# A second score pass with the keys on partitions, in a two-layer transformer kernel on eight cores

## The chip, the cores and the metric

The kernel runs on all 8 cores of one Trainium2 chip, in two dies of four cores. Each core has its own tensor engine (PE), vector engine (DVE), scalar engine (ACT), GpSimd (POOL) and DMA queues. The cores do not talk to each other. The metric is device time in microseconds of the slowest core.

## The reference, cut to what matters

`x` and `ctx_1024` are 32 batches of 64 tokens with 128 features. Layer L0 runs self attention, cross attention over `ctx_1024` and a mixture of experts; layer L1 runs causal self attention, cross attention with a learned temperature, and a quantised convolutional feed-forward.

```
x = x + _L0_attn_ref(_layernorm(x), ...)      # 16 heads of 8, softmax over 64 keys
x = x + _L0_xattn_ref(_layernorm(x), ctx_1024, ctx_1024, ...)
x = x + _L0_ffn_ref(_layernorm(x), ...)       # top 2 of 8 experts; a mean over all tokens weighs each
x = x + _L1_attn_ref(_layernorm(x), ...)
x = x + _L1_xattn_ref(_layernorm(x), ctx_1024, ctx_1024, ...)
x = x + _L1_ffn_ref(_layernorm(x), ...)

# inside both L0 attentions
scores = einsum('bhqd,bhkd->bhqk', q, k) / sqrt(8)
out = einsum('bhqk,bhkd->bhqd', softmax(scores, axis=-1), v)
```

The routing of the expert layer needs a mean over all tokens of all batches. So every core computes both L0 attentions for all 32 batches, and from there on only its own 4 batches.

## The kernel before, in words

A core keeps `x` in SBUF as 16 tiles of 128 tokens. An **item** is a pair of tiles (4 batches, 256 tokens) in one of the two L0 attentions. Items 0 to 7 are the self attention (weights `A`), items 8 to 15 the cross attention (weights `B`). A software pipeline runs over steps `i` from -3 to 19. In each step every engine runs a fixed list of jobs for several items; the lists are the functions `pipe_pe`, `pipe_act`, `pipe_dve` and `pipe_pool`, and semaphores order the engines among each other. Each engine runs its own list strictly in order.

One item goes this way. DVE computes the layernorm statistics, POOL the reciprocal root (line 291), DVE applies them (L298). PE transposes the tokens (L1478), ACT copies them to `xT`, PE projects keys and queries (L1494, L1495) and values (L1513). ACT writes `kT` and `qT`, and POOL writes `kx`, four copies of the keys, each with the rows of all but one head of a group set to zero (L1771). The 16 heads form 4 groups of 4 heads, and a group has 32 rows. A score matmul (L1527) takes 32 rows of queries of one batch as weights (64 columns) and 256 columns of `kx`. It puts the scores of 4 heads with the **queries** on 64 partitions of a PSUM bank. A group has 512 score columns.

Per group, DVE takes the row maximum (L1351) and subtracts it (L1359), ACT exponentiates (L1683), PE transposes the 4 blocks of 128 x 128 probabilities (L1538), ACT copies them back to SBUF (L1690), and PE multiplies them with the values (L1554), which stand as weights of 32 columns with a column of ones for the sum. The result comes out transposed, so ACT copies it (L1707) and PE transposes it back (L1565). DVE divides by the sum (L1369, L1375) and adds to `x` (L1388).

Items of the cross attention also get an output projection (`pipe_headsT` L1574, `pipe_out` L1582) and, one or two steps later, the normalisation and the router of the expert layer (L1592, L1602, logits on DVE L1405). In the last steps the experts' hidden layer for the core's own tokens is mixed in (`pe_hidden`, `act_hidden`, `dve_hidden`), and DVE ranks the experts tile by tile (`dve_choose`). After the pipeline come the routing totals, the expert output, and the three parts of L1 on the core's own tokens.

Of the kernel before, what the change touches and what calls it, by code (L numbers as in the profile page):

```python
# [17 lines left out]
P = 128  # L18
# [13 lines left out]
CHOSEN_TILES = (0, TILES - 8, TILES - 6, TILES)  # L32
# [13 lines left out]
          ("A_bq", 1), ("A_bk", 1), ("A_bv", D), ("gamma", 1), ("beta", 1)],  # L46
# [40 lines left out]
def build(nc, x_in, ctx_in, packs_in, out):  # L87

    at, width = offsets()
    with ExitStack() as ctx:  # L90
# [31 lines left out]
        def w(name, rows=P):  # L122
# [7 lines left out]
        xn = sb("xn", [P, 2, D])  # L130
# [7 lines left out]
        minus_half = sb("minus_half", [P, 2, 1])  # L138

        xT2 = sb("xT2", [P, 2, TOK])  # L140
        xT = xT2[:, 0, :]
        context = sb("context", [P, B * S])
        cT = context[:, 0:TOK]
        qT2 = sb("qT2", [P, 2, TOK])
        qT = qT2[:, 0, :]
        kT = sb("kT", [P, TOK])
        querybias = sb("querybias", [P, G])
        qx = sb("qx", [P, G, TOK])
        kx2 = sb("kx2", [P, 2, HG, TOK])
        kx = kx2[:, 0, :, :]  # L150
# [3 lines left out]
        vwide = sb("vwide", [P, 2, PB, H // 2, SLOT])  # L154
        headsum_T = sb("headsum_T", [P, 2, TOK])
# [3 lines left out]
        cnorm = named({"stats": sb("cstats", [P, 2, 6]), "mv": sb("cmv", [P, 2, 2]), "vareps": sb("cvareps", [P, 2, 1]),  # L159
                       "rstd": sb("crstd", [P, 2, 1]), "xn": sb("cxn", [P, 2, D])})  # L160
# [4 lines left out]
        probsT = sb("probsT", [P, 2, 4, P])  # L165

# [33 lines left out]
        silu = shifted[:].rearrange("p g (t n) -> p (g t) n", n=TOK)  # L200
# [26 lines left out]
        hs = sb("hs", [P, 2, HID])  # L227
        hr = sb("hr", [P, 2, HID])
# [7 lines left out]
        psS = [ctx.enter_context(nc.psum_tensor(f"psS{i}", [P, 512], F32)) for i in range(2)]  # L236
        psT = [ctx.enter_context(nc.psum_tensor(f"psT{i}", [P, 512], F32)) for i in range(2)]
# [5 lines left out]
        hiddenbank = [psS[0], psS[1], psQ, psT[0], psT[1]]  # L243
        maskbank = [psQ[:, 0:TOK], psQ[:, TOK:2 * TOK], psT[1][:, 0:TOK], psT[1][:, TOK:2 * TOK]]
# [8 lines left out]
        init = sems("init", "half round ones values late")  # L253
        ident = w("ident")

# [258 lines left out]
        def bias_transposes_pe(pe):  # L514

            pe.wait_ge(d.biasT.sem, d.biasT.at(1))
            for n in range(2):
                nc.tensor.transpose(psV[:, n * P:(n + 1) * P], biasT[:, n, :], ident)
# [98 lines left out]
        def pe_context(pe):  # L617
# [4 lines left out]
            for b in range(PB):  # L622
                for half in range(2):
                    r = slice(64 * half, 64 * half + 64)
                    last = nc.tensor.matmul(psT[1][r, b * 64:b * 64 + 64], cT[:, b * S:(b + 1) * S], w("E_wv")[:, r], start=True, stop=True)
# [1391 lines left out]
```

## Time and profile before

| | us |
|---|---|
| median of 3 runs | 288.37 (287.08 to 300.01) |
| the profiled execution's own time | 289.15 |
| its span on the slowest core (core 5) | 287.4 |
| spans of the 8 cores | 282.8 to 287.4 |
| PE busy | 248.5 (86%) |
| DVE busy | 207.8 (72%) |
| ACT busy | 163.4 (57%) |
| POOL busy | 78.5 (27%) |

The profiled execution took 289.15 us, of which 287.4 us lie between the first and the last instruction of the slowest core. A busy PE is not a PE at its peak: matmuls are pipelined, so the time of one part of a step is read from the start of its first row to the start of the next part's first row. Each fp32 matmul shows as two records. `PEclk` is the clock that PE was granted, in parts of full speed; 1.00 is 2.4 GHz and 0.50 is 1.2 GHz.

### The profile page before, as it was taken

How to read it: one execution, taken by the hardware profiler on the slowest of the kernel's cores; microseconds unless marked ns; L12 is line 12 of the kernel's file. 1: busy time of each engine (PE TensorE's matmuls, PEld its weight loads, DVE VectorE, ACT ScalarE, POOL GpSimd, SP SyncE). 2: the span in 40 equal slices, each digit the busy share in tenths (PEclk: the TensorE clock that was granted, in tenths of full speed). 3: DMA queues.
4: the chain of work that ended last, by engine and by line, in shares of the span. 5: the costliest groups of instructions: out<-in, count | busy, mean ns of one | idle time of the engine just before them, and what ended most of it. 6: DMA issues, size and time to landing. Idle time of an engine off the chain costs nothing.

```text
span 287.4 us, 7728 instructions; the slowest of 8 cores (282.8 to 287.4 us)
## 1 busy us (share of the span) xinstructions
PE 248.5 (86%) x3048; PEld 179.8 (63%) x3048; DVE 207.8 (72%) x569; ACT 163.4 (57%) x326; POOL 78.5 (27%) x90
## 2 busy tenths in 40 slices
PE   7278999999999999999999999899689977869992
PEld 4144676666667666767677677788567754648541
DVE  4438479889889998989999878867475732953535
ACT  2134586676668667767867767457235723862032
POOL 2341323341343234234414300015244101520000
PEclk9855799999999999999999999999689997995898
DMA  7999300000000000000000000000000000000000
GB/s 134 302 336 345 132 2 3 2 2 0 2 3 3 2 1 2 3 2 2 3 0 3 2 2 2 0 5 2 0 0 2 2 0 0 2 0 2 1 0 18
DMA packets 1619, 9.56 MB, mean 33 GB/s; under 512 B 176, under 2 KB 560, under 8 KB 1072
## 3 DMA queue, kind: packets, MB, share of 16 engines
q1 hardware_dynamic: 1584, 9.07, 10.3%
q8 instruction: 24, 0.39, 0.6%
q14 instruction: 11, 0.09, 0.1%
HBM read 8.94 MB, written 0.13 MB: 32 GB/s over the span
## 4 chain that ended last, share of the span: by engine, by line
PE 66%; DVE 13%; issue 8%; ACT 7%; DMA 3%; POOL 1%; POOLq 0%; SPq 0%; ACTq 0%; DVEq 0%
PE psT L1538 12%; PE psT L1554 12%; PE psS L1527 8%; ACT probsT L1690 4%; PE psK L1494 4%; PE psV L1513 4%; PE psQ L1527 4%; DMA x<-x_tiles 3%; PE psK L1495 3%; PE psO L1565 2%; PE psS L1014 2%; DVE xn L298 2%; PE psS L567 2%; PE psV L918 1%; PE psK L1478 1%
## 5 line engine op out<-in xcount | busy, mean ns | idle before, releaser
L1690 ACT ACTIVATE probsT<-psT 128x512 f32<-128x512 f32 x64 | 38.2, 597 | 30.2 <-PE psT L1538 30.1
L1554 PEld LDWEIGHTS psT<-probsT,vwide 128*32 128x32 f32 x1024 | 31.1, 110 | 29.3 <-ACT probsT L1690 12.7
L1554 PE MATMUL psT<-probsT,vwide 128*32 128x64 f32 x1024 | 41.4, 223 | 9.2 <-ACT probsT L1690 8.5
L1683 ACT ACTIVATE probs<-shifted 128x512 f32<-128x512 f32 x64 | 40.4, 632 | 9.1 <-DVE shifted L1359 8.9
L1538 PE MATMUL psT<-w_A,probs 128*128 128x128 f32 x256 | 42.6, 290 | 0.0
L291 POOL TENSOR_TENSOR rstd<-vareps,minus_half 128x2 f32<-128x2 f32 x19 | 13.3, 700 | 101.1 <-DVE vareps L285 71.0
L1527 PE MATMUL psS<-kx,qT 32*64 32x256 f32 x344 | 37.5, 410 | 1.0 <-DVE shifted L1359 1.0
L1771 POOL TENSOR_TENSOR kx<-kT,w_A 128x1024 f32<-128x1024 f32 x16 | 30.3, 1893 | 26.1 <-ACT kT L1674 24.2
L1351 DVE TENSOR_REDUCE rowmax<-psS 128x8 f32<-128x512 f32 x43 | 29.3, 682 | 9.3 <-PE psS L1527 9.0
L1538 PEld LDWEIGHTS psT<-w_A,probs 128*128 128x128 f32 x256 | 27.3, 142 | 6.6 <-ACT probs L1683 0.8
L1359 DVE TENSOR_TENSOR shifted<-psS,rowmax 128x512 f32<-128x512 f32 x43 | 29.6, 690 | 1.1
L1527 PE MATMUL psQ<-kx,qT 32*64 32x256 f32 x168 | 24.6, 411 | 2.0 <-DVE shifted L1359 2.0
L1527 PEld LDWEIGHTS psS<-kx,qT 32*64 32x64 f32 x344 | 16.8, 138 | 8.3 <-issue 5.5
L298 DVE TENSOR_SCALAR xn<-x,mv,rstd 128x128 f32<-128x128 f32 x38 | 13.0, 383 | 6.3 <-POOL rstd L291 6.0
L311 PE MATMUL psK<-ones 128*128 128x256 bf16 x94 | 14.6, 291 | 2.7 <-DVE esums L699 1.3
L291 POOL TENSOR_TENSOR crstd<-cvareps,minus_half 128x2 f32<-128x2 f32 x8 | 5.5, 690 | 39.3 <-DVE cvareps L285 39.3
L1351 DVE TENSOR_REDUCE rowmax<-psQ 128x8 f32<-128x512 f32 x21 | 14.3, 683 | 1.6 <-PE psS L1527 1.6
L1359 DVE TENSOR_TENSOR shifted<-psQ,rowmax 128x512 f32<-128x512 f32 x21 | 14.5, 690 | 0.6
L1527 PEld LDWEIGHTS psQ<-kx,qT 32*64 32x64 f32 x168 | 10.9, 138 | 6.1 <-issue 4.8
L1700 ACT ACTIVATE vwide<-psV 64x256 f32<-64x256 f32 x32 | 12.7, 396 | 2.6 <-PE psV L1513 1.8
L1707 ACT ACTIVATE headsum_T<-psT 128x512 f32<-128x512 f32 x16 | 9.6, 597 | 7.7 <-PE psT L1554 7.7
L311 PEld LDWEIGHTS psK<-ones 128*128 128x128 bf16 x94 | 8.7, 105 | 6.4 <-DVE esums L699 1.9
(304 smaller groups left out, 469.5 us busy)
## 6 DMA issues: line engine op xcount, KB each, us to landing
w_D<-weights_D SPq DMA_DIRECT2D x1, 2608.0 KB, 27.6
w_F<-weights_F SPq DMA_DIRECT2D x1, 1536.0 KB, 12.6
w_C<-weights_C SPq DMA_DIRECT2D x1, 1256.0 KB, 19.4
context<-ctx_T SPq DMA_DIRECT2D x1, 1024.0 KB, 16.4
x<-x_tiles SPq DMA_DIRECT2D x1, 896.0 KB, 8.5
w_E<-weights_E SPq DMA_DIRECT2D x1, 637.5 KB, 28.5
w_A<-weights_A SPq DMA_DIRECT2D x1, 326.0 KB, 5.1
w_B<-weights_B SPq DMA_DIRECT2D x1, 321.5 KB, 13.5
```

The costliest lines, as they stand in the source:

```text
L291: nc.gpsimd.tensor_tensor(b.rstd[:], b.vareps[:], minus_half[:], ALU.pow).then_inc(n.rstd.sem, 1)
L298: nc.vector.tensor_scalar(dst[:, a, :], src(a), b.mv[:, a, 0:1], b.rstd[:, a, :], ALU.subtract, ALU.mult).then_inc(n.normed.sem, 1)
L311: nc.tensor.matmul(bank[:, 0:2 * P], halves[:, 0:P], halves, start=True, stop=True)
L1351: nc.vector.tensor_reduce(rowmax[:, g, :, :].rearrange("p t h -> p (t h)"), scorebank[(G * k + g) % 3][:, :].rearrange("p (r m) -> p r m", ...
L1359: nc.vector.tensor_tensor(shifted[:, g, :].rearrange("p (r m) -> p r m", m=S), scorebank[(G * k + g) % 3][:, :].rearrange("p (r m) -> p r ...
L1527: last = nc.tensor.matmul(scorebank[(u + n) % 3][o:o + 64, (b // 2) * 256:(b // 2) * 256 + 256], qT2[rows, k % 2, b * S:(b + 1) * S], kx2[ ...
L1538: last = nc.tensor.transpose(psT[0][:, q * P:(q + 1) * P], probs[:, g, q * P:(q + 1) * P], ident)
L1554: last = nc.tensor.matmul(sumbank[o:o + SLOT, at_token:at_token + S], vwide[:, k % 2, 2 * a + b, hp, :], probsT[:, g % 2, 2 * a + q, 64 * ...
L1683: nc.scalar.activation(probs[:, g, :], shifted[:, g, :], ACT.Exp, scale=DH ** -0.5).then_inc(t.exp.sem, 1)
L1690: nc.scalar.activation(probsT[:, g % 2, :, :].rearrange("p k n -> p (k n)"), psT[0][:, :], ACT.Copy).then_inc(t.pT.sem, 1)
L1700: nc.scalar.activation(vwide[r, k % 2, :, :, VW * e:VW * e + DH], psV[r, 0:PB * 64].rearrange("p (b q d) -> p b q d", b=PB, d=DH), ACT.Cop ...
L1771: nc.gpsimd.tensor_tensor(kx2[:, k % 2, :, :], bc(kT[:], 1, 4), bc(w("headmask"), 2, TOK), ALU.mult).then_inc(t.mask.sem, 1)
```

## The change

The scores of the two L0 attentions are computed twice. The first pass is as before and serves the row maximum alone. The second pass has the **keys** on the partitions: weights are 32 rows of `kT` of one batch, and the moving operand is `qx`, the masked queries, which POOL writes as it writes `kx`. The maximum is subtracted inside PSUM. DVE splits each row maximum into three bf16 parts, PE transposes the parts in one matmul, DVE spreads them to `maxwide` (times -1 and a head selector), and a bf16 matmul with a 0/1 matrix `maxpick` adds the three parts over the partitions into the bank before the scores are accumulated. ACT's exponential then reads PSUM and writes probabilities that are already transposed. So the subtraction, the transposition of the probabilities, its copies, and the transposition back are gone. The probabilities are now the weights of the value matmul (64 columns) and the values the moving operand (18 columns).

Layernorm is applied on ACT (two 128x128 activations) in place of DVE, with a scale and a shift from POOL, which now runs three small operations per item. Maximum and exponential work on two groups (1,024 columns) at a time. Values are projected by two matmuls in place of eight. Tokens of a pair are permuted so that a batch's 64 tokens lie where the new matmuls want them. The jobs are put in another order, an item takes one more step from its scores to its values, and the pipeline has one more step (to 20). The router uses bank `psQ`, the experts' masks `psK`, and DVE ranks the tiles in parts of 8, 4 and 4 in place of 8, 2 and 6.

```diff
+        def pipe_max_parts(dve, k):
+            m, parts = maxes[:, k % 2, :, :], maxparts[:, k % 2, :, :]
+            n = 2 * HG
...
+            nc.vector.tensor_copy(parts[:, :, 0:n], m).then_inc(t.parts.sem, 1)
+            nc.vector.tensor_tensor(maxrest[:], m, parts[:, :, 0:n], ALU.subtract).then_inc(t.parts.sem, 1)
+            nc.vector.tensor_copy(parts[:, :, n:2 * n], maxrest[:]).then_inc(t.parts.sem, 1)
+            nc.vector.tensor_tensor(parts[:, :, 2 * n:3 * n], maxrest[:], parts[:, :, n:2 * n], ALU.subtract).then_inc(t.parts.sem, 1)
...
+        def pipe_block(pe, i, half):
+            m, over = (i - 2, 1) if half == 0 else (i - 1, 0)
+            scored = (2 * over, 2 * over + 1)
+            if there(m):
...
+                wait(pe, t.wide, m + 1)
+                wait(pe, t.qx, m + 1)
+                wait(pe, t.exp, 2 * m + over)
+                for e in range(2):
+                    for g in scored:
+                        nc.tensor.matmul(psT[g % 2][64 * e:64 * e + 64, :], maxpick[rows_of(g), e, :], maxwide[rows_of(g), m % 2, :],
+                                         start=True, stop=False)
+            if there(i):
+                wait(pe, t.kx, i + 1)
+                wait(pe, t.qk, 2 * i + 2)
+                wait(pe, t.rowmax, 2 * i + half)
+                natural_scores(pe, i, [(g, b) for b in range(PB) for g in (2 * half, 2 * half + 1)]).then_inc(t.nat.sem, 1)
+            if there(m):
                 for n in range(2):
...
+                    for e in range(2):
+                        for g in scored:
+                            b = 2 * e + n
+                            last = nc.tensor.matmul(psT[g % 2][64 * e:64 * e + 64, n * 256:n * 256 + 256],
+                                                    kT4[rows_of(g), m % 4, batch(b)],
+                                                    qx2[rows_of(g), m % 2, :, batch(b)], start=False, stop=(n == 1))
+                last.then_inc(t.tsc.sem, 1)
...
+            nc.tensor.transpose(psQb[:, 0:P], maxparts[:, k % 2, :, :].rearrange("p g s -> p (g s)"), identb[:]).then_inc(t.max_ps.sem, 1)
...
+        def pipe_values(pe, k, half):
...
+            for g in (2 * half, 2 * half + 1):
+                for h in range(HG):
+                    for n in range(2):
+                        head = HG * g + h
+                        last = nc.tensor.matmul(psO[64 * n:64 * n + 64, head * 2 * VW:(head + 1) * 2 * VW],
+                                                ring[:, g, n * 256 + h * S:n * 256 + h * S + S],
+                                                vbd3[:, k % 3, n, head, :, :].rearrange("p e v -> p (e v)"), start=True, stop=True)
...
+        def pipe_exp(act, k, half):
+            u = 2 * k + half
+            wait(act, t.tsc, u + 1)
+            wait(act, t.pv, 2 * (k - 2) + half + 1)
+            nc.scalar.activation(probsTring[k % 2][:, 2 * half:2 * half + 2, :].rearrange("p g n -> p (g n)"), psTT[:, :], ACT.Exp,
+                                 scale=DH ** -0.5).then_inc(t.exp.sem, 1)
```

PE's list in a step of the self attention, before, from the tokens of the next-but-one item to the transposition back (names without buffer numbers; `x8` counts matmuls):

```order
L1478 MATMUL psK<-w_A,xn 128x128 x2
L1527 MATMUL psS<-kx,qT 64x256 x8
L1554 MATMUL psT<-probsT,vwide 32x64 x8
L1538 MATMUL psT<-w_A,probs 128x128 x4
L1513 MATMUL psV<-w_A,xT 64x64 x8
L1494 MATMUL psK<-xT,w_A 128x256
L1495 MATMUL psK<-xT,w_A 128x256
L1554 MATMUL psT<-probsT,vwide 32x64 x8
L1538 MATMUL psT<-w_A,probs 128x128 x4
L1565 MATMUL psO<-w_A,headsum_T 128x128 x4
```

After these rows the step has 8 more score matmuls, then values and transpositions twice more. With the change, a step from its tokens on reads like this; ahead of it stand one more block (the rows of L1603, L1586 and L1615 again) and 16 value matmuls:

```order
L1545 MATMUL psK<-w_A,xn 128x128 x2
L1603 MATMUL psT<-maxwide,maxpick 64x512 x4
L1586 MATMUL psS<-kx,qT 64x256 x8
L1615 MATMUL psT<-qx,kT 64x256 x8
L1638 MATMUL psO<-vbd,shifted 64x18 x16
L1561 MATMUL psK<-xT,w_A 128x256
L1562 MATMUL psK<-xT,w_A 128x256
L1573 MATMUL psV<-w_A,xT 128x128 x2
L1625 MATMUL psQ<-identb,maxparts 128x128
```

The 20 transpositions of a step are gone; 16 matmuls of scores (L1615), 8 of the maximum (L1603) and one transposition of its parts (L1625) have come. ACT's list at the end of the pipeline, before, from the last copy of summed heads on:

```order
L1707 ACTIVATE headsum_T<-psT 128x512
L1720 ACTIVATE tokT<-psK 128x256
L1713 ACTIVATE headsT<-psV,w_B 128x256
L796 ACT_TABLE_LOAD
L796 ACTIVATE shifted<-psS 128x256 x2
L1720 ACTIVATE tokT<-psK 128x256
L796 ACTIVATE shifted<-psQ 128x256
L796 ACTIVATE shifted<-psT 128x256 x2
L1720 ACTIVATE tokT<-psK 128x256
L836 ACTIVATE selT<-psO 8x256
L1761 ACT_TABLE_LOAD
```

The same place with the change, from the normalisation of the last pair but one to the copy of the last pair's router tokens:

```order
L1384 ACTIVATE cxn<-x,c_shift,c_rstd 128x128 x2
L818 ACT_TABLE_LOAD
L818 ACTIVATE squares<-psS 128x256 x2
L1759 ACTIVATE headsT<-psV,w_B 128x256
L1766 ACTIVATE tokT<-psQ 128x256
L1384 ACTIVATE cxn<-x,c_shift,c_rstd 128x128 x2
L818 ACTIVATE squares<-psT 128x256 x2
L818 ACTIVATE squares<-psS 128x256
L858 ACTIVATE selT<-psO 8x256
L1796 ACT_TABLE_LOAD
...
L1766 ACTIVATE tokT<-psQ 128x256
```

The last `headsT` stood ahead of the first table load and now stands behind it and the two activations that need it; the last `tokT` stood ahead of the second table load and now stands behind it.

## Rows read from the trace of the kernel before

**Rows 1.** The page: granted clock in 40 slices of 7.2 us, in tenths.

```profile
PEclk9855799999999999999999999999689997995898
```

**Rows 2.** Stretches of core 5: length, then busy time by engine, clock, DMA.

```profile
33.00:186.60 153.60, 143.52 (x2160) 105.59 (x2158) 134.64 (x368) 107.93 (x216) 46.77 (x45) 1.00 0.01 2
```

**Rows 3.** Timeline of PE, one step of the self attention: start, length, row.

```profile
77.10 0.38 PE L1478 MATMUL psK<-w_A,xn 128*128 128x128 f32 x2
77.41 1.09 PE L1527 MATMUL psS<-kx,qT 32*64 32x256 f32 x16
78.44 0.64 PE L1554 MATMUL psT<-probsT,vwide 128*32 128x64 f32 x16
...
79.59 0.69 PE L1513 MATMUL psV<-w_A,xT 128*64 128x64 f32 x16
80.21 0.70 PE L1494 MATMUL psK<-xT,w_A 128*128 128x256 f32 x2
...
81.27 0.64 PE L1554 MATMUL psT<-probsT,vwide 128*32 128x64 f32 x16
...
85.80 0.64 PE L1554 MATMUL psT<-probsT,vwide 128*32 128x64 f32 x16 [0.69 <-ACT probsT L1690]
...
86.86 0.38 PE L1478 MATMUL psK<-w_A,xn 128*128 128x128 f32 x2
```

**Rows 4.** Timeline of PE, cross attention with routing, steps 13 and 14.

```profile
153.00 0.38 PE L1592 MATMUL psK<-w_A,cxn 128*128 128x128 f32 x2
...
163.71 0.38 PE L1592 MATMUL psK<-w_A,cxn 128*128 128x128 f32 x2
...
166.11 0.38 PE L1574 MATMUL psV<-w_A,heads 128*128 128x128 f32 x2
166.33 0.51 PE L1602 MATMUL psK<-w_C,tokT 128*128 128x8 f32 x4
166.96 0.64 PE L1554 MATMUL psT<-probsT,vwide 128*32 128x64 f32 x16
...
168.02 0.61 PE L1582 MATMUL psV<-w_B,headsT 128*128 128x128 f32 x4
168.56 0.66 PE L1527 MATMUL psS<-kx,qT 32*64 32x256 f32 x8
```

**Rows 5.** Timeline of PE on core 0, value matmuls of L1's cross attention.

```profile
258.28 0.65 PE L417 MATMUL psO<-vcontext,context 128*64 128x18 f32 x16
...
259.44 1.58 PE L417 MATMUL psO<-vcontext,context 128*64 128x18 f32 x48
```

**Rows 6.** Timeline of PE, bf16 matmuls of 256 columns, one after another.

```profile
196.15 0.39 PE L843 MATMUL psQ<-selT,selmat 8*128 8x256 bf16 x2
196.37 0.38 PE L843 MATMUL psT<-selT,selmat 8*128 8x256 bf16 x2
```

**Rows 7.** Groups of instructions: busy time, mean ns, idle time ahead.

```profile
L1690 ACT ACTIVATE probsT<-psT 128x512 f32<-128x512 f32 x64 | 38.2, 597 | 30.2 <-PE psT L1538 30.1
L291 POOL TENSOR_TENSOR rstd<-vareps,minus_half 128x2 f32<-128x2 f32 x19 | 13.3, 700 | 101.1 <-DVE vareps L285 71.0
L1771 POOL TENSOR_TENSOR kx<-kT,w_A 128x1024 f32<-128x1024 f32 x16 | 30.3, 1893 | 26.1 <-ACT kT L1674 24.2
L1351 DVE TENSOR_REDUCE rowmax<-psS 128x8 f32<-128x512 f32 x43 | 29.3, 682 | 9.3 <-PE psS L1527 9.0
```

**Rows 8.** Timeline of all engines near the start.

```profile
11.91 2.16 DVE L298 TENSOR_SCALAR xn<-x,mv,rstd 128x128 f32<-128x128 f32 x2 [0.82 <-POOL rstd L291]
...
17.81 0.70 PE L1527 MATMUL psS<-kx,qT 32*64 32x256 f32 x4
```

**Rows 9.** Timelines of PE, ACT and DVE at the pipeline's end.

```profile
186.57 0.70 PE L788 MATMUL psS<-ownT,w_C 128*128 128x256 f32 x2
...
190.09 1.28 ACT L796 ACT_TABLE_LOAD   x1
...
196.25 0.17 DVE L1405 TENSOR_TENSOR logits<-psK,w_C 128x16 f32<-128x16 f32 x1 [1.26 <-PE psK L1602]
```

More of the change, by code:

```diff
@@ L31 @@
 ITEMS = 2 * PAIRS
[L32 removed]
+CHOSEN_TILES = (0, TILES - 8, TILES - 4, TILES)
 E8, FI = 8, 64
@@ L251, in build, with batch @@
         loads = {"A": load.A, "B": load.B, "C": load.C, "D": load.D, "E": load.E, "F": load.F}
-        init = sems("init", "half round ones values late")
+        init = sems("init", "half round ones values late parts consts")
         ident = w("ident")
+        def batch(b):
+            at_token = (b % 2) * P + (b // 2) * S
+            return slice(at_token, at_token + S)
         def pair(t, j):
@@ L624, in pe_context @@
                     r = slice(64 * half, 64 * half + 64)
-                    last = nc.tensor.matmul(psT[1][r, b * 64:b * 64 + 64], cT[:, b * S:(b + 1) * S], w("E_wv")[:, r], start=True, stop=True)
+                    last = nc.tensor.matmul(psT[1][r, b * 64:b * 64 + 64], cT[:, batch(b)], w("E_wv")[:, r], start=True, stop=True)
             last.then_inc(e.v_ps.sem, 1)
@@ L1365, in pipe_heads, with pipe_factors @@
-        def pipe_heads(dve, k):
-            wait(dve, t.o_ps, k + 1)
-            for a in range(2):
-                nc.vector.reciprocal(rsum[:, a, :].rearrange("p (q e) -> p q e", e=2),
-                                     natural[:, a, :, 0:2 * VW].rearrange("p q (e v) -> p q e v", v=VW)[:, :, :, DH]).then_inc(t.recip.sem, 1)
-            wait(dve, t.recip, 2 * k + 2)
+            pipe_norm_stats(dve, norm_in, k, tile_of(x, k % PAIRS), inorm[k % 2], k - 1, twice=not second(k))
+        def pipe_factors(pool, k):
+            pipe_norm_factors(pool, norm_in, k, inorm[k % 2], k - 1)
@@ L1558, in pipe_back @@
-        def pipe_back(pe, k):
-            wait(pe, t.sumT, k + 1)
-            wait(pe, t.heads, 2 * k)
-            for a in range(2):
-                for half in range(2):
-                    o = a * TOK + half * P
-                    last = nc.tensor.transpose(psO[:, o:o + P], headsum_T[:, half, a * P:(a + 1) * P], ident)
-            last.then_inc(t.o_ps.sem, 1)
+            for n in range(2):
+                last = nc.tensor.matmul(psV[:, n * D:(n + 1) * D], tokens_of(k)[:, n * P:(n + 1) * P],
+                                        w(p + "_wv"), start=True, stop=True)
```

502 lines of the change are left out of this document (244 added, 258 removed).

## The prediction, made before the changed kernel had run

> **What bounds the kernel now.** I read the stretches first. From 33.0 to 186.6 us the pipeline fills 153.6 us, more than half the span; PE is busy for 143.5 of them at full clock, DVE for 134.6, ACT for 107.9, POOL for 46.8 [rows 2]. So PE's list is the bound, with DVE close behind. Then the timeline of PE inside one step. A step of the self attention takes 9.76 us, from 77.10 to 86.86 [rows 3]. In it, PE stands still once, for 0.69 us, until ACT has copied a group of transposed probabilities: there is one bank for them, and PE has too little else to do meanwhile. A step of the cross attention with routing takes 10.71 us, 153.00 to 163.71 [rows 4]. Four percent of 289.15 us can come from nowhere else than these steps: nothing after 196.4 us is touched in kind or number, apart from a few access patterns.
>
> **The new step on PE.** All prices are start to start at full clock.
>
> - A block is 4 matmuls of the maximum (bf16, 512 columns), 8 first-pass scores and 8 second-pass scores. Eight scores take 1.03 us, 77.41 to 78.44 [rows 3]. The second pass has the same shape and the same alternation over two strips of rows and two of columns, so it costs the same or less. The matmuls of the maximum are bounded by rows of bf16 matmuls, two of 256 columns in 0.22 us [rows 6], so 0.11 per 256 columns and 0.22 for one of 512: 0.22 us if the four run side by side, 0.88 if one after another. They lie on four different quarters of the used tile grid exactly as the scores do, and 8 fp32 scores in 1.03 us are only possible side by side: 8 matmuls x 256 columns x 4 passes of fp32 would be 3.5 us at 0.11 each. I take 0.22. Unchained, a block is 0.22 + 2 x 1.03 = 2.28 us; if the three parts run into each other, the lead of about 0.17 is paid once and it is 2.1. I take 2.18.
> - Values: 16 matmuls of 64 weights and 18 columns per half, 32 records. The nearest rows have that very shape: 16 records 0.65 us long, 48 records 1.58 [rows 5], so 0.029 us per further record. 32 records end (0.65 - 0.07 overlap) + 16 x 0.029 = 1.05 us after they start.
> - Tokens 0.31 and projection 1.06 as now (77.10 to 77.41, 80.21 to 81.27) [rows 3]. The value projection is two matmuls of 128x128, priced like the output projection, 168.02 to 168.56, 0.54 [rows 4]. The transposition of the parts is one matmul of 128 columns, about 0.15 (between one record of rows 6 and a quarter of a microsecond).
>
> Sum: 2 x 2.18 + 2 x 1.05 + 0.31 + 1.06 + 0.54 + 0.15 = **8.5 us** against 9.76. Routing and output add what they add now: heads 0.22 (166.11 to 166.33), router 0.63 (to 166.96), output 0.54 [rows 4], the router's tokens 0.31 as other tokens; 1.70, so 10.2 against 10.7. Without any stall, the old lists are 9.07 and 10.7: in work alone PE saves 0.5 us per item, and the stall is the other 0.7, which only the self attention has.
>
> One rule of the Trainium skill stands against the many small matmuls. TensorE: Matmul & The Clock Gate, section Part 1, puts a matmul at about 62 ns whenever its instructions are decoded by the sequencer's microcode, however few columns it has. By that, 64 value records would take 4.0 us per item and the step 10.4 us. By the trace, that does not hold here: 0.029 us per record [rows 5].
>
> **Whether the others keep up with 8.5 us.** DVE loses the subtraction and the norm. Its maximum of 1,024 columns costs between 0.68 and 2 x 0.68 = 1.37 us [rows 7], near the upper end; I take 1.25. A step has two, the spread 0.7, statistics 1.0, four small operations on the parts about 0.9, division and residual about 1.5: 6.6 us. ACT's two exponentials of 1,024 are at most 2 x 0.60 each [rows 7], I take 1.05; with copies, values and norm it has about 5 us. POOL gets a second mask of 1.89 and three small operations of which one is the 0.70 power [rows 7]: 2 x 1.89 + 0.7 + 0.5 + 0.65 = 5.6 us, 6.9 with routing. None is the bound.
>
> Waits inside a step, counted from its start. Bank `psT` is free for the next block when the exponential is done: second pass ends at 2.2, exponential 2.3 to 3.35, PE wants the bank at 2.2 + 1.05 + 0.31 = 3.55. So the stall that vanishes is replaced by a hand-over with 0.2 us to spare, the tightest one. First-pass banks: first half ends 1.3, maximum to 2.6, wanted at 3.8. Parts of the maximum: second half of the first pass at 4.8, maximum to 6.1, parts to 7.0, PE wants them at 8.35. Queries' masks, factors and keys' masks have a step or more. Behind a late part there wait on PE the whole next block, on DVE the spread.
>
> **Start.** The first scores start at 17.81 at half clock [rows 1, 8]; x and weights arrive as before, so again there. At half clock: half of the first pass 2.1, tokens 0.6, wait for the maximum to 21.1, second half 2.1, projection 2.1, values 1.1, parts 0.3, that is 26.6; step 1 has half a pass, tokens, a block without values, projections, during which the clock comes back: step 2, the first full one, starts at 34.0.
>
> **Sum.** Nine steps (2 to 10) of 8.5 reach 110.5. Step 11 has heads and output, 9.3: 119.8. Steps 12 and 13 at 10.2: 140.2. Steps 14 and 15 lack tokens and projection (1.37): 157.9. Step 16 lacks the first pass and the value projection but gets two hidden chunks of 1.06: 8.4, 166.3. In step 17 a block of 1.3, values, routing and values again end at **171.3**. Now the last values end at 186.57 [rows 9]: 15.3 us gained.
>
> **The tail gives 2.6 back.** From there to the last logits it is 9.7 us now, 186.57 to 196.25 [rows 9]. The extra step and ACT's order lengthen it, though two operations less (copy of sums, transposition back) stand in it. The last `headsT` copy waits behind a table load of 1.28 [rows 9] and two activations that themselves wait for the norm of the pair before; so output and residual come 5.2 us after the last values, the norm's factors 7.8, its application 8.5. Three activations, the copy of `selT` and a second table load of 1.28 stand ahead of the last router copy: logits at 12.3. Ranking 4 tiles in place of 6 saves 0.5. The rest is as before.
>
> 289.15 - 15.3 + 2.6 - 0.5 = 275.9 us, against the profiled execution. The median of the runs shown is 0.8 lower, so the forecast is **275 us**, 4.6% faster.
>
> **Bounds.** Blocks chained to 2.1 and no loss in the tail: 16 x 0.16 + 2.6 = 5 less, 270; a start 2 us better, 268. Blocks of 2.28 (+3), a start 3 us later because PE pauses more and the clock stays at 1.2 GHz longer (its slices read 5, 5, 7 [rows 1]), and 0.2 us of waits per step (+3): 284.
>
> **Rivals.**
>
> *The hand-over of `psT` is a wait again.* If the exponential of 1,024 needs 1.2 us (twice 0.60) and semaphores 0.3, PE waits 0.3 in every step up to 10 and less behind it: +4, 279. It is inside the range.
>
> *POOL and DVE in each other's way.* Two normalisations took DVE 2.16 us at 11.91, where a pair has 0.6, while POOL wrote its mask beside them [rows 8]. The changed kernel has a mask on POOL in 3.8 of 8.5 us. If the four operations on the parts meet one, up to 1.9 us late against a slack of 1.35: 0.55 per step, +9, 284. Against it: the masks should be through by 4.3, the parts come at 6.1. The Trainium skill (GPSIMD Engine Reference, Key points) says that POOL shares its SBUF interfaces with DVE instructions that have two SBUF inputs or use a fast two-port mode; by this rule the subtractions on the parts are exposed, and the maxima and the spread, which read PSUM, are not.
>
> *The maximum's matmuls run one after another: slower.* Place: the head of each of 32 blocks. Price: 0.88 - 0.22 = 0.66 each, 21 us together: 296, 2.7% slower. It decides from 0.60 us per block on. For it: no row shows bf16 matmuls of 512 columns side by side. Against it: the same strips and order as the scores beside them.
>
> *It does not shorten the loop:* some wait I don't see makes the step 9.4 to 9.8 us, 288 or so.
>
> **Chances.** Forecast's own case with its bounds, 268 to 282: 0.70. Waits from `psT` or POOL, 279 to 285: 0.11. A step as long as now, 283 to 292: 0.09. Serial matmuls or another chain, above 294: 0.06. Below 268: 0.04. So 268 to 285 holds about 8 in 10. A change of 2%, 5.8 us, is what a measurement of this kernel tells from none. Faster by more than that, below 282.6: 0.80; within it 0.13; slower 0.07.
>
> **What would show it.** In the changed profile: the tokens of two successive steps 8.5 us apart in the self attention and 10.2 in the routed part; L1603 about 0.2 us ahead of L1586; 32 records of L1638 in 1.05; no idle time ahead of L1603 from ACT; PE's last L1638 ending near 171; 12 us from there to the last logits; PE busy some 15 us less, DVE and ACT 35 or more less, POOL some 40 more. A step longer than 9.4, idle PE ahead of L1603 or L1625, or L1603 taking 0.9, would show it wrong.

## The result, and the profile after

The changed kernel takes **296.65 us** (median; 293.78 to 297.44), the kernel before 288.4 in the same session. The ratio is 1.027, 95% interval 1.016 to 1.038: it is slower, though the lower end of the interval lies under 2%. The forecast was 275 us, range 268 to 285, with 7% for slower. The profiled execution took 295.87 us, its span on the slowest core (core 2) is 294.1.

The page of the changed kernel: busy time, share of the span and instructions of each engine, and the granted clock in 40 slices.

```profile
PE 249.3 (85%) x3192; PEld 182.4 (62%) x3192; DVE 179.7 (61%) x475; ACT 134.5 (46%) x262; POOL 118.1 (40%) x156
PEclk9999995966977958975799855576889996895797
```

DVE and ACT lost 28 and 29 us of busy time, less than the 35 or more that were forecast; POOL gained 40, as forecast. PE, from which 15 us should have gone, is as busy as before. The clock row points to the reason. Before, the loop ran at full clock almost throughout [rows 1]; now slices of 5, 6 and 7 stand all over it. The next rows are stretches of core 2 (start and end, length, busy time and records of PE, PEld, DVE, ACT, POOL, then the clock, DMA share and GB/s): the loop, and two parts of it.

```profile
33.00:189.00 156.00, 139.98 (x2311) 106.88 (x2295) 109.85 (x278) 76.10 (x143) 77.39 (x91) 0.78 0.01 2
33.60:40.10 6.50, 6.50 (x153) 5.24 (x149) 6.03 (x15) 4.97 (x9) 5.32 (x7) 1.00 0.01 3
176.00:190.00 14.00, 14.00 (x142) 10.70 (x135) 3.35 (x14) 3.56 (x6) 1.04 (x3) 0.50 0.00 1
```

The mean of 0.78 over the loop, where [rows 2] have 1.00, is a switching between the two levels: 0.44 of 156 us, about 69 us, at 1.2 GHz. In the last stretch PE is busy 14.00 of 14.00 us at half clock.

**The full-clock step is shorter than forecast.** Timeline of PE, the changed kernel, core 0 (start, length, row): one step of the self attention, from tokens to tokens.

```profile
33.56 0.44 PE L1545 MATMUL psK<-w_A,xn 128*128 128x128 f32 x2
33.93 0.41 PE L1603 MATMUL psT<-maxwide,maxpick 32*64 32x512 bf16 x4
34.04 0.45 PE L1586 MATMUL psS<-kx,qT 32*64 32x256 f32 x4
34.17 0.38 PE L1615 MATMUL psT<-qx,kT 32*64 32x256 f32 x4
34.27 0.42 PE L1586 MATMUL psS<-kx,qT 32*64 32x256 f32 x4
...
35.13 1.11 PE L1638 MATMUL psO<-vbd,probs 128*64 128x18 f32 x32
36.18 0.70 PE L1561 MATMUL psK<-xT,w_A 128*128 128x256 f32 x2
...
37.14 0.61 PE L1573 MATMUL psV<-w_A,xT 128*128 128x128 f32 x4
37.65 0.23 PE L1625 MATMUL psQ<-identb,maxparts 128*128 128x128 bf16 x1
37.81 0.41 PE L1603 MATMUL psT<-maxwide,maxpick 32*64 32x512 bf16 x4
...
39.01 1.11 PE L1638 MATMUL psO<-vbd,shifted 128*64 128x18 f32 x32
40.05 0.44 PE L1545 MATMUL psK<-w_A,xn 128*128 128x128 f32 x2
```

33.56 to 40.05 is 6.5 us, against 8.5 forecast and 9.76 before [rows 3]. Values take 1.05 us (35.13 to 36.18), exactly as forecast. But a whole block takes 1.20 (33.93 to 35.13) in place of 2.18: the records of L1586 and L1615 alternate, four by four, 0.1 to 0.2 us apart. The two passes work on different strips of rows (groups 0 and 1 in one, 2 and 3 in the other), which fits eight matmuls under way where I had counted four.

**Then come waits that the old step did not have.** Timeline of PE, DVE and POOL of the same core some steps later; behind a row stands the idle time ahead of it and what ended it.

```profile
78.22 0.22 PE L1625 MATMUL psQ<-identb,maxparts 128*128 128x128 bf16 x1
78.53 1.89 POOL L1802 TENSOR_TENSOR kx<-kT,w_A 128x1024 f32<-128x1024 f32 x1 [1.45 <-ACT kT L1733]
78.68 2.02 DVE L1469 TENSOR_TENSOR x<-heads,x 128x256 f32<-128x256 f32 x1
80.38 2.07 POOL L1808 TENSOR_TENSOR qx<-qT,w_A 128x1024 f32<-128x1024 f32 x1
80.62 2.11 DVE L972 TENSOR_SCALAR w_F<-w_F 128x512 f32<-128x512 f32 x1
82.77 0.49 DVE L973 TENSOR_SCALAR w_F<-w_F,wmean 128x512 f32<-128x512 f32 x1
83.29 0.69 DVE L1444 TENSOR_TENSOR maxwide<-psQ,maxsign 128x512 bf16<-128x512 bf16 x1
84.04 0.64 PE L1603 MATMUL psT<-maxwide,maxpick 32*64 32x512 bf16 x4 [2.99 <-DVE maxwide L1444]
```

The parts of the maximum are transposed at 78.22. The spread (L1444), which the next block needs, could follow. On DVE there stand ahead of it the residual L1469 and two operations on L1's feed-forward weights. Beside POOL's masks the residual takes 2.02 us and L972 2.11; the shortest residual of this core is 0.43, and L973, the same shape as L972 without a mask beside it, is 0.49. Each of the two long ones ends 0.3 us behind its mask. So the spread starts at 83.29 and PE stands still for 2.99 us. The clock has changed within it: L1603 takes 0.64 us, 0.41 at 37.81. From 83.6 to 93.8 this core is granted 0.50. There all of PE's work is slow:

```profile
107.67 1.90 PE L1638 MATMUL psO<-vbd,shifted 128*64 128x18 f32 x32
```

That is the same 32 value records in 1.90 us, again on core 0 at half clock.

**The tail.** Timeline of ACT, PE and DVE on core 2, the changed kernel, from the last values (187.16) on.

```profile
187.16 1.90 PE L1638 MATMUL psO<-vbd,shifted 128*64 128x18 f32 x32
188.99 1.22 PE L810 MATMUL psT<-ownT,w_C 128*128 128x256 f32 x2
190.91 1.28 ACT L818 ACT_TABLE_LOAD   x1
...
193.23 0.47 ACT L1759 ACTIVATE headsT<-psV,w_B 128x256 f32<-128x256 f32 x1 [0.37 <-PE psV L1649]
...
199.86 1.28 ACT L1796 ACT_TABLE_LOAD   x1
201.16 0.20 ACT L1796 ACTIVATE warm<-minus_round 128x1 f32<-128x1 f32 x1
201.26 0.36 ACT L1766 ACTIVATE tokT<-psQ 128x256 f32<-128x256 f32 x1
201.68 1.02 PE L1677 MATMUL psQ<-w_C,tokT 128*128 128x8 f32 x4 [2.40 <-ACT tokT L1766]
202.74 0.17 DVE L1475 TENSOR_TENSOR logits<-psQ,w_C 128x16 f32<-128x16 f32 x1 [2.50 <-PE psQ L1677]
```

The last values end, by the start of PE's next row, at 188.99, and the last logits start at 202.74: 13.8 us, where 9.7 was measured before in the same way and 12.3 forecast. The mechanism is the one named (both copies wait behind table loads). In this stretch the clock is 0.75.

**The sum closes.** The last values end 17.7 us later than forecast (189.0 against 171.3), the tail is 1.5 longer, and what follows takes 91.4 us where I had 90.7. 275.9 + 17.7 + 1.5 + 0.7 = 295.8, and 295.87 was measured.

### The profile page after: what moved, and what is told of

Same layout as the page of the kernel before. It is cut to its first block, busy times and chain, and to the rows that moved or that the text cites. A ratio compares the mean times of both kernels' runs of the same rounds, so it can differ in the third digit from the quotient of the medians.

```text
span 294.1 us, 7749 instructions; the slowest of 8 cores (285.0 to 294.1 us)
## 1 busy us (share of the span) xinstructions
PE 249.3 (85%) x3192; PEld 182.4 (62%) x3192; DVE 179.7 (61%) x475; ACT 134.5 (46%) x262; POOL 118.1 (40%) x156
## 3 DMA queue, kind: packets, MB, share of 16 engines
q1 hardware_dynamic: 1584, 9.08, 10.1%
## 4 chain that ended last, share of the span: by engine, by line
PE 57%; DVE 21%; issue 10%; ACT 6%; DMA 3%; POOL 2%; POOLq 0%; SPq 0%; DVEq 0%; ACTq 0%
PE psO L1638 10%; PE psT L1615 6%; PE psS L1586 6%; DVE maxes L1420 5%; PE psK L1561 3%; PE psT L1603 3%; DMA x<-x_tiles 3%; PE psK L1562 2%; PE psV L1573 2%; PE psS L1035 2%; PE psV L1657 2%; PE psQ L1677 2%; PE psS L588 1%; PE psK L573 1%; PE psQ L573 1%
## 5 line engine op out<-in xcount | busy, mean ns | idle before, releaser
L1420 DVE TENSOR_REDUCE maxes<-psS 128x16 f32<-128x1024 f32 x32 | 39.1, 1223 | 22.6 <-PE psS L1586 22.0
L1586 PE MATMUL psS<-kx,qT 32*64 32x256 f32 x512 | 43.5, 463 | 3.8 <-DVE maxes L1420 3.8
L1615 PE MATMUL psT<-qx,kT 32*64 32x256 f32 x512 | 41.5, 450 | 0.0
L1808 POOL TENSOR_TENSOR qx<-qT,w_A 128x1024 f32<-128x1024 f32 x16 | 30.8, 1926 | 8.4 <-PE psT L1615 8.4
L1741 ACT ACTIVATE probs<-psT 128x1024 f32<-128x1024 f32 x16 | 16.4, 1023 | 29.7 <-PE psT L1615 29.7
L1741 ACT ACTIVATE shifted<-psT 128x1024 f32<-128x1024 f32 x16 | 16.4, 1023 | 22.3 <-PE psT L1615 22.3
L1638 PEld LDWEIGHTS psO<-vbd,shifted 128*64 128x64 f32 x512 | 21.6, 175 | 7.0 <-issue 6.9
L1586 PEld LDWEIGHTS psS<-kx,qT 32*64 32x64 f32 x512 | 20.5, 156 | 7.9 <-issue 6.2
L1638 PEld LDWEIGHTS psO<-vbd,probs 128*64 128x64 f32 x512 | 19.3, 159 | 6.5 <-issue 6.5
L1638 PE MATMUL psO<-vbd,shifted 128*64 128x18 f32 x512 | 23.3, 239 | 0.0
L1615 PEld LDWEIGHTS psT<-qx,kT 32*64 32x64 f32 x512 | 20.7, 155 | 3.6 <-issue 1.2
L1638 PE MATMUL psO<-vbd,probs 128*64 128x18 f32 x512 | 21.0, 228 | 0.0
L1603 PE MATMUL psT<-maxwide,maxpick 32*64 32x512 bf16 x128 | 14.7, 450 | 6.8 <-DVE maxwide L1444 6.8
L1374 POOL TENSOR_TENSOR in_rstd<-in_vareps,minus_half 128x2 f32<-128x2 f32 x16 | 11.2, 698 | 19.1 <-DVE in_vareps L1366 11.4
L1444 DVE TENSOR_TENSOR maxwide<-psQ,maxsign 128x512 bf16<-128x512 bf16 x16 | 11.0, 687 | 5.3 <-PE psQ L1625 5.3
```

The lines of the kernel that those rows point to most:

```text
L1374: nc.gpsimd.tensor_tensor(b.rstd[:], b.vareps[:], minus_half[:], ALU.pow).then_inc(n.rstd.sem, 1)
L1420: nc.vector.tensor_reduce(maxes[:, k % 2, 2 * half:2 * half + 2, :], psSS[:, :].rearrange("p (g r m) -> p g r m", g=2, m=S), AX.X, ALU.max ...
L1586: last = nc.tensor.matmul(psS[g % 2][o:o + 64, (b // 2) * 256:(b // 2) * 256 + 256], qT4[rows_of(g), k % 4, batch(b)], kx2[rows_of(g), k % ...
L1603: nc.tensor.matmul(psT[g % 2][64 * e:64 * e + 64, :], maxpick[rows_of(g), e, :], maxwide[rows_of(g), m % 2, :], start=True, stop=False)
L1615: last = nc.tensor.matmul(psT[g % 2][64 * e:64 * e + 64, n * 256:n * 256 + 256], kT4[rows_of(g), m % 4, batch(b)], qx2[rows_of(g), m % 2, ...
L1638: last = nc.tensor.matmul(psO[64 * n:64 * n + 64, head * 2 * VW:(head + 1) * 2 * VW], ring[:, g, n * 256 + h * S:n * 256 + h * S + S], vbd ...
```

## The experiments

All ratios are to the kernel before, run on the same chip, with 95% intervals. Theory: PE waits for DVE, whose last operations are stretched by POOL's masks, and the chip grants the lower clock to a PE that waits, or whose work is thin. Rivals: the many small matmuls are slow themselves; the side-by-side passes cost something; another engine is the bound.

### More work on PE, in the changed kernel

```diff
+        def filler(bank, n):
+            halves = ones[:].bitcast(BF16)
+            for _ in range(n):
+                nc.tensor.matmul(bank, halves[:, 0:P], halves, start=True, stop=True)
...
+                wait(pe, t.exp, 2 * m + over)
+                filler(psT[0][:, 0:256], 4)
                 wait(pe, t.wide, m + 1)
                 wait(pe, t.qx, m + 1)
-                wait(pe, t.exp, 2 * m + over)
...
-            wait(pe, t.parts, 4 * k + 4)
             wait(pe, t.wide, k)
             wait(pe, c.logits, k - 4 - PAIRS + 1)
+            filler(psQ[:, 0:256], 4)
+            wait(pe, t.parts, 4 * k + 4)
```

These are bf16 matmuls of 128x128 weights and 256 columns whose results are overwritten: 12 per step, 8 in place of 4 in the second run (24 per step).

> The changed kernel with 12 bf16 matmuls of 256 columns of ones more per step: 4 ahead of each block's wait for maxwide, 4 ahead of the wait for the parts of the maximum. Their results are overwritten. Theory 1 (the clock): the changed kernel loses its time because PE is granted 1.2 GHz in about half of the loop (0.82 over the span, 0.94 before); the fillers cost about 1.3 us per step at full clock, but the clock stays at 1.00 in more of the loop, mean over 0.88, and the time falls from 296.7 to 275-288. Theory 2 (DVE's chain through maxwide and maxes is the bound, the clock only follows): the fillers change little, 293-300. Theory 3 (PE's own work is the bound): 16 x 1.3 us more, 305-320.

> As e1_fill4 with 24 filler matmuls per step, about 2.6 us at full clock. Theory 1: if 12 do not hold the clock, 24 do: clock in the loop 1.00, step 9.1 to 9.5 us in the self attention, 275-288. If 12 already held it, this one is 10-20 us slower than e1_fill4. Theory 2: 295-302. Theory 3: 320-340.

Measured: 294.99 us, 1.021 (1.016 to 1.027) with 12, and 292.09 us, 1.013 (1.009 to 1.018) with 24. With 12 the gain on 296.65 can't be told from none; with 24 the kernel is faster, although PE has more to do, so PE's work as such was not the bound. No theory's range holds both times: the clock rose as theory 1 had it, but the time missed its 275 to 288, and 294.99 lies in the range of theory 2, in which DVE's chain is the bound. The runs with DVE's list reordered, further on, show that both have a part. The loop of the second run, core 2:

```profile
33.00:187.90 154.90, 150.26 (x2686) 119.93 (x2683) 112.06 (x274) 76.42 (x146) 78.49 (x90) 0.99 0.01 2
```

The clock is held at 0.99 where it was 0.78, and a loop with 375 more records takes 10.3 us more busy time. The full-clock step grows from 6.5 to 9.0 us, 0.10 us per added matmul, and eats most of the gain.

### The same amount of instructions on an eighth of the array

```diff
-                nc.tensor.matmul(bank, halves[:, 0:P], halves, start=True, stop=True)
+                nc.tensor.matmul(bank[0:64], halves[rows, 0:64], halves[rows], start=True, stop=True)
```

> e2_fill8 with fillers on 32 rows x 64 columns of the array in place of 128 x 128, the same 24 per step and the same 256 columns of data each. If it is only PE's being occupied that keeps the clock, it is held as in e2_fill8 (0.93 over the span, 292). If it matters how much of the array works, the clock is lost as in the changed kernel (0.82), and the fillers only cost time: 298-315.

Measured: 320.2 us in the profiled execution; in the three others the slowest core was granted 0.72 to 0.75 and took 346 to 364 us, so no ratio is given. All lie above the 298 to 315 expected for a lost clock. The step is 9.2 us at full clock. Stretches of core 2: the whole loop, then parts of it.

```profile
33.00:213.50 180.50, 179.60 (x2705) 142.50 (x2700) 110.41 (x283) 78.64 (x149) 78.93 (x92) 0.84 0.01 2
82.00:170.00 88.00, 87.99 (x1580) 71.63 (x1579) 68.54 (x168) 44.82 (x88) 51.14 (x59) 1.00 0.01 3
160.00:170.00 10.00, 9.99 (x181) 8.09 (x179) 5.90 (x17) 4.89 (x10) 4.47 (x5) 1.00 0.01 2
170.00:172.00 2.00, 2.00 (x27) 1.54 (x33) 0.78 (x2) 1.06 (x3) 0.00 (x0) 0.66 0.00 0
172.00:198.00 26.00, 26.00 (x239) 19.81 (x225) 7.54 (x26) 6.24 (x11) 2.93 (x4) 0.50 0.00 1
```

PE is busy in the two long stretches to the last 0.01 us, and gets full clock in one and half in the other. Between them, at about 171 us, the clock falls without any wait: PE is busy 9.99 of the 10.00 us ahead and 2.00 of 2.00 in the fall. In the whole loop PE is idle for 0.9 of 180.5 us, and the clock is 0.84, where large fillers held 0.99 with 4.6 us of idle time. So a wait is not needed for the lower clock, and a busy PE is not enough to keep the higher one. Which of the two small measures (32 rows or 64 columns of weights) matters was not tried.

### The passes not side by side

```diff
-            pipe_block(pe, i, 0)
+            pipe_natural(pe, i, 0)
...
+            if there(i - 2):
+                pipe_values(pe, i - 2, 0)
+            pipe_second(pe, i, 0)
```

The first pass, then values, then maximum and second pass, in both halves.

> The changed kernel with PE's list in another order: the first-pass scores of a half stand ahead of the value matmuls, the maximum and the second pass behind them, so that the two passes no longer run side by side on eight quarters of the tile grid. The work is the same. Theory 1 (side by side the passes are over sooner, PE then stands idle and the clock falls): PE works some 0.8 us longer per block at full clock but waits less for DVE, the clock stays up longer, 280-292. Theory 2 (DVE's chain is the bound): the maximum of the second half starts earlier against the wait for its parts, 285-293, the clock unchanged. Theory 3 (PE's work is the bound): slower, 300-315.

Measured: 328.66 us, 1.139 (1.133 to 1.145), much slower. That is above the ranges of all three theories. The step at full clock is 8.5 us, the very number that I had forecast for the changed kernel. So side by side is worth 2 us per step, and is no cause of the loss. Stretches of core 2 (the loop, and a part of it), then one of the shortest core, core 6, in the last steps:

```profile
33.00:221.80 188.80, 181.96 (x2275) 121.44 (x2275) 101.27 (x277) 73.44 (x142) 76.66 (x91) 0.72 0.01 2
60.00:90.00 30.00, 30.00 (x310) 18.35 (x306) 13.45 (x41) 9.59 (x18) 10.88 (x12) 0.56 0.00 1
161.00:195.00 34.00, 33.06 (x295) 23.37 (x288) 11.08 (x40) 9.46 (x17) 3.53 (x9) 0.50 0.01 1
```

On core 6 PE is busy for 33.06 of 34.00 us, at half clock. This run isolates the assumption on the clock: it has the step of the forecast, and on core 2 PE waits 6.7 us in the whole loop, 1.4 at most in one place. Still the loop takes 188.8 us where the forecast had 138.3 (33.0 to 171.3). A mean of 0.72 is 106 us at half clock, which cost about 53 us by an estimate (work of half that time done at half speed); that is about the whole difference. In one execution the cores take from 291.6 us at a clock of 0.88 to 327.0 at 0.76, and in each of the six some core is at 0.76 and takes 326 to 328 us.

### Less work on PE, in the kernel before

```diff
+THIN = 1
...
-            for q in range(4):
+            for q in range(4 if k == 0 else THIN):
                 last = nc.tensor.transpose(psT[0][:, q * P:(q + 1) * P], probs[:, g, q * P:(q + 1) * P], ident)
```

Three of four transpositions of probabilities are left out from the second item on.

> The kernel before with 1 of the 4 transpositions of probabilities per group from the second item on (the others are left out, so old blocks are read). It takes 12 x 0.12 = 1.5 us of full-array work per item from PE, and no wait of another engine. Theory 1 (less work for PE brings the clock down): the clock in the loop is no longer 1.00 throughout, and the time does not fall by more than 2 us, or rises to 290-305. Rival (PE's list is the bound and the clock holds): 15 items x 0.4 to 1.2 us less, 270-283, clock 1.00 in the loop.

Measured: 282.07 us, 0.979 (0.975 to 0.982). Steps of the self attention take 8.5 us in place of 9.8 at full clock. But the last values end at 182.4 (core 0), only 3.2 us earlier than before: from 116 to 125 us and in part of 140 to 150 the clock is near half in this kernel too, and three steps take 11.4 to 13.2 us where they took 10.2 to 10.7. The time lies in the range of the rival, and the clock does what theory 1 said. The fall of the clock does not need anything of the change. Each of the two falls stands right behind a wait for DVE (2.55 us at 115.3, 2.02 at 143.5) that the kernel before did not have, so this run does not tell thin work from waits: with less of its own work PE also waits more. Short waits alone did not bring the clock down: from 33.0 to 112.7 us PE is idle for 9.0 of 79.7 us here, 1.1 at most in one place, at 1.00.

### DVE's list in another order

```diff
                 pipe_max_parts(dve, i)
+            if there(i - 3) and not second(i - 3):
+                pipe_residual(dve, i - 3)
+            if 5 <= i < 12:
+                weights_dve(dve, i - 5)
+            if i == 12:
+                taps_dve(dve)
             if there(i - 2):
                 pipe_heads(dve, i - 2)
-                if not second(i - 2):
-                    pipe_residual(dve, i - 2)
```

The residual of a self-attention item comes one step later and ahead of the division; the weights of L1's feed-forward are done one or two operations per step (before in pairs, in steps 5 to 9), their mean earlier; the matmul that adds up this mean on PE, and PE's wait for it, move too. No work is added or removed. The second run adds the 12 fillers, the third moves the residual alone.

> The changed kernel with DVE's list in another order, no filler on PE: the residual of a self-attention item one step later and ahead of the next heads, the preparation of the last layer's weights one operation per step in place of two, ahead of the heads too, and the mean of its weights earlier. In the changed kernel these stood at the end of a step, met POOL's masks (0.42 us became 1.77 to 2.02, 0.49 became 2.11) and made PE wait up to 3 us for maxwide. Theory A (these collisions cause the waits, and the waits let the clock fall): the waits for maxwide go, the clock in the loop rises above 0.85, time 278-288. Theory B (the clock falls whatever the waits, since the new lists give the array too little to do): clock in the loop stays at 0.75-0.85, time 290-297.

> e5_dve with the 12 filler matmuls per step of e1_fill4. Theory A and B alike: no waits, clock 1.00 in the loop, steps of 7.7 us in the self attention and 9.2 to 9.6 in the routed part, last values at 165-172, time 266-276. If it is above 282, neither the collisions nor the clock explain what the change lost.

> The changed kernel with one edit: DVE adds the residual of a self-attention item one step later, between the parts of the maximum and the division, in place of behind the division. All operations are kept. Theory A (collisions at the end of DVE's list start the loss): the addition takes 0.42 us in place of up to 2.02, the waits of PE for maxwide shrink but those caused by the operations on the weights of L1's feed-forward (2.11 us each, twice) stay. It gets part of the 20 us that the full reordering brought: 286 us, 282 to 291. Theory B (the weight operations alone did it): no change, 295 to 298. Theory C (the residual alone did it): 277 to 280.

Measured: 276.6 us, 0.959 (0.948 to 0.969); with fillers 273.04 us, 0.946 (0.940 to 0.952); the residual alone 277.9 us, 0.964 (0.957 to 0.971). The full reordering comes out just under the range of theory A, the run with fillers in its range, and the residual alone in that of theory C, where I had put 286 us. The residual alone brings 18.7 of the 20 us, and the weights' place nothing that can be told (1.3 us, with overlapping intervals). DVE and POOL in the run with the residual alone, core 0:

```profile
67.90 0.42 DVE L1469 TENSOR_TENSOR x<-heads,x 128x256 f32<-128x256 f32 x1
68.49 1.89 POOL L1802 TENSOR_TENSOR kx<-kT,w_A 128x1024 f32<-128x1024 f32 x1 [1.21 <-ACT kT L1733]
...
70.34 2.08 POOL L1808 TENSOR_TENSOR qx<-qT,w_A 128x1024 f32<-128x1024 f32 x1
70.70 2.00 DVE L973 TENSOR_SCALAR w_F<-w_F,wmean 128x512 f32<-128x512 f32 x1
```

All eight residuals now take 0.42 us, since they end before the mask starts. L973, 0.49 us in the changed kernel, now meets a mask and takes 2.00: it is the meeting that costs, not the operation. The loop of this run, core 2:

```profile
33.00:175.70 142.70, 129.11 (x2326) 98.29 (x2326) 105.95 (x276) 77.64 (x147) 79.80 (x90) 0.86 0.01 2
```

Against the changed kernel the loop is 13.3 us shorter. PE's idle time in it fell by 2.4 (16.0 to 13.6), its busy time by 10.9, with the same instructions. So four fifths of what the residual brings in the loop is clock, and one fifth the waits themselves. The other 5.4 of this core's 18.7 us lie behind the loop, where the order is the same and the mean clock 0.92 in place of 0.82.

With fillers on both sides the waits count for more. Core 2, 12 fillers, DVE's list as in the change and reordered:

```profile
33.00:186.40 153.40, 141.35 (x2485) 107.91 (x2467) 111.90 (x273) 75.56 (x142) 79.21 (x90) 0.91 0.01 2
33.00:166.20 133.20, 129.61 (x2474) 101.44 (x2462) 99.79 (x273) 75.12 (x142) 77.67 (x90) 0.97 0.01 3
```

The loop is 20.2 us shorter, of which 8.5 are idle time (12.1 to 3.6). So DVE's order is not only a way to the clock: its waits are paid as such.

Are the waits the whole reason of the lower clock? No. The kernel before has 10.1 us of idle PE in 153.6 at 1.00 [rows 2], 0.8 at most in one place; the small fillers leave 0.9 us of idle time, and the clock is 0.84. Both the waits and the kind of work count, and how much each counts in the changed kernel is open.

### A thinner mask

```diff
-            nc.gpsimd.tensor_tensor(qx2[:, k % 2, :, :], bc(qT4[:, k % 4, :], 1, HG), bc(w("headmask"), 2, TOK), ALU.mult).then_inc(t.qx.sem, 1)
+            n = HG if k < 2 else 1
+            nc.gpsimd.tensor_tensor(qx2[:, k % 2, 0:n, :], bc(qT4[:, k % 4, :], 1, n), bc(w("headmask")[:, 0:n], 2, TOK), ALU.mult).then_inc(t.qx.sem, 1)
```

From the third item on POOL masks the queries of one head of four.

> The changed kernel in which POOL masks the queries for one head of four only from the third item on (so three quarters of qx are old). It takes 1.4 us of POOL per step and leaves DVE's and PE's lists as they are. Theory A (POOL's masks delay DVE): fewer DVE operations are stretched, time 4-10 us less, 287-293. Rival (the mask is not in DVE's way): unchanged, 294-298.

Measured: 287.88 us, 0.998 (0.995 to 1.000), 8.8 us less than the changed kernel. It is in the range of theory A. L972 takes 0.83 us in place of 2.11. The residual still takes up to 2.03, since it meets the keys' mask, which is whole. The collision is with POOL's masks; a thinner mask of the queries brings less than half of what moving the residual brings.

### How much filling, and the tail

The reordered kernel with 6 and with 24 fillers, and with 12 and another end of ACT's list:

```diff
             if routed(i - 4):
                 pipe_route_copy(act, i - 4)
+            if i == ITEMS + 2:
+                act_hidden(act, (0, 1))
+            if i == ITEMS + 3:
+                act_choices(act)
+                nc.scalar.activation(warm[:], minus_round[:], ACT.Sigmoid)
```

(They stood at the end of steps `ITEMS + 1` and `ITEMS + 2`; DVE's `dve_hidden(dve, (0, 1))` moved from the end of step `ITEMS + 1` to behind the last residual.)

> The reordered kernel (276.6 us without, 273.0 with 12 added matmuls per step) with 6 added bf16 matmuls of 128x128 weights and 256 columns per step, 0.6 us per step at full clock. If what holds the clock is how much dense work stands in a step, 6 lie between: loop clock 0.91 to 0.95, 274 to 276 us. If the fills only help where PE would wait anyway, 6 do as well as 12, 272 to 273.

> The reordered kernel with 24 added matmuls per step. The clock in the loop was 0.97 with 12, so there is nothing left to win there: if the added matmuls are plain work once the clock is held, steps of 9.0 us in place of 7.7 over 11 steps, 14 us more: 284 to 288 us. If time were set by the other engines, 273 to 276.

> The reordered kernel with 12 added matmuls per step, and in the last steps ACT copies the last headsT and the last router tokens ahead of the activations of the experts' hidden layer and their table loads (DVE's product with them moved behind the last residual). In the kernel without this edit PE waits 1.9 us for headsT, 2.4 for the router's tokens, and 13.8 us pass from the last values to the last logits. If these two waits are on the path: headsT 2.3 us earlier, tokens 1.5 earlier, 10 to 10.5 us there, 269 to 270 us in all. If the work moved behind (selT, hidden layer) then ends last, or the clock falls in it: no change, 272.5 to 273.5.

| fillers per step | DVE's list as in the change | DVE's list reordered |
|---|---|---|
| 0 | 296.65 | 276.6 |
| 6 | | **264.63**, 0.917 (0.914 to 0.920) |
| 12 | 294.99 | 273.04 |
| 24 | 292.09 | 292.25, 1.011 (1.007 to 1.016) |

Both expectations for 6 fillers missed it: 274 to 276 and 272 to 273. The step is 7.1 us long, and the loop on core 2 reads

```profile
33.00:158.20 125.20, 120.01 (x2392) 92.50 (x2376) 99.83 (x272) 75.13 (x143) 77.94 (x90) 0.97 0.01 3
```

Six hold the clock as well as twelve (0.97 both), and each further one is plain work: 8.4 us from 6 to 12, 19.2 from 12 to 24. The 24 were forecast at 284 to 288 and cost more, since they are also paid in the steps ahead of and behind the 11 that I had counted. In the last line both orders of DVE cost the same: with 24 fillers the step is 9.0 us, and the late spread hides behind them.

The order of the tail gives 271.56 us, 0.940 (0.937 to 0.944), 1.5 us less than 273.04; 269 to 270 was forecast. The last copy of tokens stands ahead of the second table load now (core 2):

```profile
176.81 0.38 ACT L1777 ACTIVATE tokT<-psQ 128x256 f32<-128x256 f32 x1 [1.56 <-PE psQ L1675]
...
177.25 0.61 PE L1685 MATMUL psQ<-w_C,tokT 128*128 128x8 f32 x4 [0.47 <-ACT tokT L1777]
```

From the end of the last values to the start of the last logits it is 11.4 us in place of 13.6, so 2.2 of the forecast 3.3 to 3.8: with the two waits gone or short, PE waits 1.9 us for DVE's part of the hidden layer, the transposition at 176.34 comes behind PE's work on the experts' choices, and behind the logits PE waits 2.4 us for a tally of DVE. The tail with 6 fillers was not run. The fastest kernel of the study is the reordered one with 6 fillers, 264.6 us. Of the 5.2 us that its PE still idles in the loop, 3.65 stand in one place (ahead of the tokens at 120.08) where the profile shows nothing that PE waits for; the changed kernel has such a gap of 3.45 us on core 0. Its cause is open.

## Why the prediction was wrong, point by point

- **"All prices are start to start at full clock"** is the step that failed. It was written as a convention of reading, and was an assumption on the changed kernel: that it is granted what [rows 2] show. The loop's clock was 0.78. The run with the passes not side by side has the forecast's own step of 8.5 us and nearly no waits, and misses by its clock alone. On core 2 of the changed kernel the terms can be put together by an estimate: 171.3 forecast for the end of the last values, less 31.4 for 32 shorter blocks, less 1.7 for the earlier start, plus 16.0 of idle PE, plus half of 69 us at half clock, gives 188.5; 189.0 was measured.
- **Block, 2.18 us:** mis-sized, 1.20. The two passes overlap, as different strips. With it the step (8.5) is 6.5 and the routed step (10.2) 8.3 (core 2, 152.49 to 160.80). This error had the other sign, and hid the next one: with a step of 8.5 us DVE's 6.6 would have left 1.9 to spare.
- **"None is the bound":** in the step of 6.5 us DVE is busy for 6.03. The sizes were right (maximum 1.22 against 1.25, spread 0.69 against 0.7, parts 0.18 to 0.19 each, mask 1.93, exponential 1.02 against 1.05), but the residual has no 1.6 us to lose in it. Waits were put at 0.2 us per step at most; PE was idle for 16.0 us in the 16 steps of the loop, about 1 us per step. This is the second step that failed.
- **The rival with POOL and DVE** had the right mechanism, and a price per meeting that was near (up to 1.9 us late forecast, 1.6 measured), at the wrong operations. The parts were rarely met; the residual and the weights were, at the end of the list, which decides when the spread starts. From [rows 8] that could have been read: what counts is the place of the masks against every SBUF operation of DVE, not only the new ones. The Trainium skill (GPSIMD Engine Reference, Key points) names as exposed the DVE instructions with two SBUF inputs or in a two-port mode. These rows agree: the stretched operations read and write SBUF only, the residual with two inputs, and the maxima, which read PSUM, stayed at 1.22.
- **Hand-over of `psT`:** no wait from ACT ahead of L1603, right. **Serial matmuls of the maximum:** false; L1586 starts 0.11 us behind L1603, and the slower result has another cause than this rival, although its number (296) is near.
- **Start, step 2 at 34.0:** 1.7 to 2.7 us too late. The tokens at 33.56 on core 0 stand behind the first block and values of step 2, which itself starts at 31.31 (32.34 on core 2).
- **Tail, +2.6:** the mechanism was right, the size 4.1; part of that is the clock (0.75).

## What to carry to other kernels

Before counting the gain of work taken off a PE that is the bound, ask whether what is left still earns the clock: here a full-clock step of 6.5 us in place of 9.76 was followed by half clock for 44% of the loop, and 0.6 us per step of useless full-array matmuls won back 12 us. When one engine's step shrinks, lay the other engines' lists against the new length, and look which operation stands ahead of the one that the bound engine waits for; moving one addition by one step was worth 19 us. Put DVE's SBUF-only operations where POOL is not streaming.

## What the runs showed of the hardware

- A PE that was busy 26.00 of 26.00 us, 14.00 of 14.00 and 33.06 of 34.00 was granted 0.50 (1.2 GHz) throughout. The clock also fell from 1.00 while PE was busy 9.99 of 10.00 and then 2.00 of 2.00 us. Added matmuls over the full array went with 0.97 to 0.99 over the loop, the same number over an eighth of it with 0.84.
- fp32 matmuls of two instruction groups with 32 rows each on different strips ran side by side: 16 of them, with 4 bf16 ones of 512 columns, in 1.20 us.
- One POOL multiplication of 128x1024 in SBUF held a DVE operation beside it from 0.42 to 2.02 us, from 0.49 to 2.00 and to 2.11, that is until about 0.3 us behind the end of the multiplication.
